# Two-layer transformer with a mixture of experts: matmuls on 128 columns, extra matmuls ahead of TensorE's waits, and weights loaded and split one phase earlier

**Trace summary.** One profiled execution on the slowest core, in us unless ns is written; L12 is line 12 of the kernel. 1 busy time (PEld: TensorE's weight loads), 2 busy tenths in 40 slices (PEclk: granted clock), 3 DMA queues, 4 the chain that ended last, 5 costly groups with the idle time before them and its releaser, 6 DMA issues. The chain is left out here.

```text
span 2708.0 us, 43742 instructions
## 1 busy us (share of the span) xinstructions
PE 2310.3 (85%) x16000; PEld 1491.2 (55%) x16000; DVE 1663.4 (61%) x2622; ACT 1205.3 (45%) x1731; POOL 865.4 (32%) x1226
## 2 busy tenths in 40 slices
PE   6758888888887799998995997878996999999952
PEld 4421221222121477775563765566775999999951
DVE  2768999999996533333763664553333666666634
ACT  1325888888887043442332333034542333333310
POOL 0441111111110022221443111006703666666556
PEclk9777999999999899999875999889997999999985
DMA  4452222222221200000233443430202222222124
GB/s 162 146 178 83 72 68 66 72 68 68 70 68 55 78 1 0 0 0 23 92 104 109 134 133 113 146 118 10 101 14 92 76 77 76 77 76 76 40 64 150
DMA packets 164917, 213.66 MB, mean 79 GB/s; under 512 B 24784, under 2 KB 123760, under 8 KB 161648
## 3 DMA queue, kind: packets, MB, share of 16 engines
q1 hardware_dynamic: 158576, 194.21, 22.1%
q0 software_dynamic: 6144, 16.79, 2.0%
HBM read 110.14 MB, written 99.61 MB: 77 GB/s over the span
## 5 line engine op out<-in xcount | busy, mean ns | idle before, releaser
L993 DVE TENSOR_REDUCE att_top<-att_ps_m 128x1 f32<-128x512 f32 x1024 | 635.6, 684 | 30.6 <-PE att_ps_m L903 29.5
L979 ACT ACTIVATE att_prob<-att_ps_s 128x1024 f32<-128x1024 f32 x512 | 502.9, 1024 | 94.1 <-PE att_ps_s L921 94.1
L903 PE MATMUL att_ps_m<-att_kx,att_qx 56*128 56x512 bf16 x1024 | 331.3, 393 | 87.4 <-DVE att_top L993 73.6
L921 PE MATMUL att_ps_s<-att_qx,att_kx 59*128 59x512 bf16 x1024 | 319.4, 387 | 2.1 <-ACT att_prob L979 1.8
L903 PEld LDWEIGHTS att_ps_m<-att_kx,att_qx 56*128 56x128 bf16 x1024 | 81.4, 93 | 421.8 <-DVE att_top L993 349.7
L2157 POOL TENSOR_TENSOR exp_hid_low<-exp_hid,exp_hid_high 128x256 fp32r<-128x256 f32 x320 | 245.5, 791 | 208.4 <-DVE exp_hid_high L2190 208.4
L933 PE MATMUL att_ps_o<-att_prob,att_v 128*32 128x512 f32 x2048 | 273.6, 606 | 0.8 <-ACT att_prob L979 0.5
L2190 DVE CAST exp_hid_high<-exp_hid 128x256 fp32r<-128x256 f32 x320 | 132.1, 424 | 135.5 <-ACT exp_hid L2120 133.8
L124 PE MATMUL exp_ps_h<-exp_x_low,exp_w_high 128*128 128x256 f32 x640 | 193.7, 303 | 2.8 <-POOL exp_w_low L2146 2.8
L2120 ACT ACTIVATE exp_hid<-exp_ps_h,exp_b 128x256 f32<-128x256 f32 x320 | 152.2, 476 | 87.7 <-PE exp_ps_h L126 80.2
L837 POOL TENSOR_TENSOR att_neg<-att_zero,att_top 128x16 f32<-128x16 f32 x64 | 14.2, 221 | 543.4 <-DVE att_top L993 543.4
(11 more groups left out here) (282 smaller groups left out, 5282.9 us busy)
## 6 DMA issues: line engine op xcount, KB each, us to landing
o_rows<-att_o SPq DMA_DIRECT2D x96, 256.0 KB, 2.2
exp_w<-in_exp_w SPq DMA_DIRECT2D x16, 1024.0 KB
att_qx<-q_parts SPq DMA_DIRECT2D x128, 112.0 KB
q_parts<-prj_parts SPq DMA_DIRECT2D x16, 768.0 KB, 3.6
att_qx<-q_parts SPq DMA_DIRECT2D x32, 384.0 KB
expert_rows<-row_zero SPq DMA_DIRECT2D x42, 256.0 KB, 3.0
exp_rows<-expert_rows SPq DMA_DIRECT2D x42, 256.0 KB
expert_out<-exp_y SPq DMA_DIRECT2D x40, 256.0 KB
```

The lines of the kernel that those rows point to most:

```text
L903: pe.matmul(bank(step)[:, :], qx[u][lo:lo + DOT, jj, q * P:(q + 1) * P], kx[u][lo:lo + DOT, :], start=True, stop=True).then_inc(s_unit, 1)
L921: mm = pe.matmul(ps_s[half][:, j % HALF, :], kx[u][lo:lo + FULL, kt * P:(kt + 1) * P], qx[u][lo:lo + FULL, j // TILES, :], start=True, sto ...
L979: act.activation(prob[:, kt % 2, HALF * half:HALF * (half + 1), :], ps_s[half][:, :, :], ACT.Exp, scale=SCALE).then_inc(s_prob, 1)
L993: dve.tensor_reduce(top[n % 2][:, col:col + 1], bank(("top", UNITS * n + m))[:, :], AX.X, ALU.max).then_inc(s_top, 1)
```

**Timings so far.**

- time, median of 3 runs: 2711.55 us (2708.44 to 2714.93)
- the profiled execution's own time: 2709.85 us
- its span in the profile: 2708.0 us
- TensorE matmul busy: 2310.3 us (85%)
- VectorE busy: 1663.4 us (61%)
- ScalarE busy: 1205.3 us (45%)
- GpSimd busy: 865.4 us (32%)
- mean granted TensorE clock: 0.921 of full speed

**Task.**

```python
def layer(x, c, wmod, attn, ffn):              # layers 0 and 1, x is (8, 512, 256)
    sa, ca, ga, sb, cb, gb = split(c @ wmod)    # c through SiLU; six vectors of 256 for each batch
    x = x + gate(ga) * attn(layernorm(x) * (1 + ca) + sa)
    return x + gate(gb) * ffn(layernorm(x) * (1 + cb) + sb)
# attn 0: 32 query heads, 8 key heads, rotary, full softmax over 512
# ffn 0:  silu(x W1) * (x W3), Walsh-Hadamard transform of 1024, W2
# attn 1: 16 query heads, 4 key heads, rotary, q and k scaled to unit length, window of 32
# ffn 1, the mixture of experts:
probs_full = softmax(xt @ gate_w)               # 8 experts
top_p, top_i = lax.top_k(probs_full, 2)
for k in range(2):
    # each expert takes at most 640 tokens of each choice, in order of the tokens
    buf = zeros((E, cap, D)).at[e, pos_c].set(xt * keep, mode='drop')
    h = gelu(einsum('ecd,edf->ecf', buf, w1) + b1)
    y = einsum('ecf,efd->ecd', h, w2) + b2
    y = y + einsum('ecr,erd->ecd', gelu(einsum('ecd,edr->ecr', buf, wd)), wu)
    out = out + y[e, pos_c] * keep * w
sh = gelu(xt @ sw1 + sb1) @ sw2 + sb2           # the shared expert, for every token
out = out + 0.2 * (sh + gelu(xt @ swd) @ swu)
```

**Change tried.** The change has four parts.

1. Small matmuls move 128 columns (120 for the lengths) instead of 1, 8 or 20: the moving operand is repeated through a broadcast access, or is the whole of `mean_of`, and only the first columns of the result are read. The modulation also waits for each layer's weights by themselves.
2. `fill` puts matmuls whose result is overwritten next ahead of waits of TensorE: one or two in each `pe_var` of the projections, one before the first `pe_wide`, and 4 to 6 at the start of the windowed attention, of both output projections, of the feed-forward block and of the experts.
3. The shared expert's weights are loaded and split in the phase of the rows, with the high and low halves of its first batch.
4. The first expert's weights are loaded and split in the phase of the shared expert, into memory that the rows of the tokens leave free once they are sent; the experts' phase loads its rows first.

```diff
@@ -118,6 +118,20 @@
...
+def repeated(x, times):
+    rows, n = x.shape
+    return x.rearrange("p (o n) -> p o n", o=1).broadcast_to([rows, times, n])
+def fill(pe, k, dst, count):
+    n = dst.shape[-1]
+    for _ in range(count):
+        pe.matmul(dst, k.mean_of[:, :], k.x[:, 0, 0:n], start=True, stop=True)
...
@@ -164,12 +179,13 @@
...
                 pe.wait_ge(s_silu, 1)
-                pe.wait_ge(s_wmod, 32)
                 for l in range(2):
+                    pe.wait_ge(s_wmod[l], 16)
                     for m in range(6 * DT):
                         for c in range(DT):
-                            mm = pe.matmul(ps_mod[:, l, m, :], wmod[:, l, c, m * P:(m + 1) * P],
-                                           cond_silu[:, l, c, :], start=(c == 0), stop=(c == DT - 1))
+                            mm = pe.matmul(ps_mod[:, l, m, :].rearrange("p (r b) -> p r b", b=B),
+                                           wmod[:, l, c, m * P:(m + 1) * P],
+                                           repeated(cond_silu[:, l, c, :], P // B), start=(c == 0), stop=(c == DT - 1))
                 mm.then_inc(s_mm, 1)
...
@@ -273,7 +289,7 @@
...
-        self.ps_wide, self.ps_var = ps(name + "_ps_wide", [P, S]), ps(name + "_ps_var", [P, QT])
+        self.ps_wide, self.ps_var = ps(name + "_ps_wide", [P, S]), ps(name + "_ps_var", [P, QT, P])
...
@@ -304,19 +320,20 @@
...
-    def pe_var(self, pe, b):
+    def pe_var(self, pe, b, fills=0):
+        wait(pe, self.s_std, b)
+        fill(pe, self.k, self.ps_var[:, :, :].rearrange("p q n -> p (q n)"), fills)
...
-        wait(pe, self.s_std, b)
...
-                mm = pe.matmul(self.ps_var[:, q:q + 1], self.sq[b % self.deep][:, c, q * P:(q + 1) * P], self.k.mean_of[:, 0:1],
+                mm = pe.matmul(self.ps_var[:, q, :], self.sq[b % self.deep][:, c, q * P:(q + 1) * P], self.k.mean_of[:, :],
...
-        act.activation(self.std[:, :], self.ps_var[:, :], ACT.Sqrt,
+        act.activation(self.std[:, :], self.ps_var[:, :, 0], ACT.Sqrt,
...
@@ -481,7 +498,8 @@
...
-                        mm = pe.matmul(ps_s[:, q, :], sq[t][0:r, q * P:(q + 1) * P], by_head[t][0:r, :],
+                        mm = pe.matmul(ps_s[:, q, 0:P // HEADS * HEADS].rearrange("p (r n) -> p r n", n=HEADS),
+                                       sq[t][0:r, q * P:(q + 1) * P], repeated(by_head[t][0:r, :], P // HEADS),
...
@@ -495,7 +513,8 @@
...
                 norm.pe_mean(pe, 0)
-                norm.pe_var(pe, 0)
+                norm.pe_var(pe, 0, 2)
+                fill(pe, k, ps_x[0][:, :], 1)
                 pe.wait_ge(s_set, 4)
...
@@ -505,7 +524,7 @@
...
                     if b + 1 < B:
-                        norm.pe_var(pe, b + 1)
+                        norm.pe_var(pe, b + 1, 1 if unit else 2)
                     product(b, 1)
...
@@ -1219,6 +1238,7 @@
...
+                fill(pe, k, bank(("top", 0))[:, :], 5)
...
@@ -1376,6 +1396,7 @@
...
+                fill(pe, k, ps_i[0][:, 0, :], 5)
...
@@ -1488,6 +1509,7 @@
...
+                fill(pe, k, ps_g[0][:, :], 4)
...
@@ -1596,6 +1621,8 @@
...
+                for dst, name in ((w1, "sw1"), (w2, "sw2")) + small:
+                    sp.dma_start(dst.ap(), ins[name]).then_inc(s_w, 16)
...
@@ -1606,6 +1633,9 @@
...
+                for n, (dst, src) in enumerate(((w1_2, w1[:, :, :]), (w2_2, w2[:, :, :]), (h2, h[:, :, batch(0)]))):
+                    pool.wait_ge(s_high, n + 1)
+                    pool.tensor_tensor(dst[1][:, :, :], src, dst[0][:, :, :].bitcast(FP32), ALU.subtract).then_inc(s_low, 1)
...
@@ -1615,7 +1645,8 @@
...
-                            mm = pe.matmul(ps_l[:, q, :], h[:, c, tile], gate_w[:, c, :], start=(c == 0), stop=(c == DT - 1))
+                            mm = pe.matmul(ps_l[:, q, :].rearrange("p (r n) -> p r n", n=E), h[:, c, tile],
+                                           repeated(gate_w[:, c, :], P // E), start=(c == 0), stop=(c == DT - 1))
...
@@ -1654,6 +1685,11 @@
...
+                    if b == 1:
+                        act.wait_ge(s_w, 16 * (2 + len(small)))
+                    if b in (1, 2, 3):
+                        dst, src = ((w1_2, w1[:, :, :]), (w2_2, w2[:, :, :]), (h2, h[:, :, batch(0)]))[b - 1]
+                        act.copy(dst[0][:, :, :], src).then_inc(s_high, 1)
...
@@ -1741,18 +1784,19 @@
...
-                for dst, name in ((w1, "sw1"), (b1, "sb1"), (wd, "swd"), (w2, "sw2"), (wu, "swu"), (b2, "sb2")):
-                    sp.dma_start(dst.ap(), ins[name]).then_inc(s_w, 16)
+                for dst, name in (("wd", "wd"), ("wu", "wu"), ("b1", "b1")):
+                    sp.dma_start(expert[dst].ap(), ins["exp_" + name][0:1].rearrange(
+                        "o p a n -> p (o a) n" if name == "wd" else "o p n -> p (o n)")).then_inc(s_small, 16)
+                sp.dma_start(expert["b2"].ap(), ins["exp_b2"][0:1, :].broadcast_to([P, D])).then_inc(s_small, 16)
+                for w, name in enumerate(("w1", "w2")):
+                    wait(sp, s_raw_low, 2 * w)
+                    sp.dma_start(raw[:, :], ins["exp_" + name][0:1].rearrange("o p a n -> p (o a n)")).then_inc(s_raw, 16)
...
-                pool.wait_ge(s_w_high, 1)
-                pool.tensor_tensor(w1_2[1][:, :, :], w1[:, :, :], w1_2[0][:, :, :].bitcast(FP32), ALU.subtract).then_inc(s_w_low, 1)
-                low_h(pool, 0, 0)
-                pool.wait_ge(s_w_high, 2)
-                pool.tensor_tensor(w2_2[1][:, :, :], w2[:, :, :], w2_2[0][:, :, :].bitcast(FP32), ALU.subtract).then_inc(s_w_low, 1)
+                pool.sem_inc(s_h_low, 1)
...
@@ -1764,6 +1808,13 @@
...
+                pool.wait_ge(s_small_high, 1)
+                pool.tensor_tensor(expert["wd_2"][1][:, :, :], expert["wd"][:, :, :], expert["wd_2"][0][:, :, :].bitcast(FP32),
+                                   ALU.subtract).then_inc(s_small_low, 1)
+                for w in range(2):
+                    for q in range(2):
+                        pool.wait_ge(s_raw_high, 2 * w + q + 1)
+                        pool.tensor_tensor(piece(w, q, 1), raw_part(q), piece(w, q, 0).bitcast(FP32), ALU.subtract).then_inc(s_raw_low, 1)
...
@@ -1807,8 +1856,7 @@
...
-                pe.wait_ge(s_w, 16 * 6)
-                one(0, 0, True)
+                one(0, 0)
...
@@ -1844,14 +1892,18 @@
...
-                split_h(0, 0)
-                act.wait_ge(s_w, 16 * 6)
-                for w, w_2 in ((w1, w1_2), (w2, w2_2)):
-                    act.copy(w_2[0][:, :, :], w[:, :, :]).then_inc(s_w_high, 1)
+                act.sem_inc(s_h_high, 1)
...
+                act.wait_ge(s_send, 16 * TOP * TT)
+                act.wait_ge(s_small, 16 * 4)
+                act.copy(expert["wd_2"][0][:, :, :], expert["wd"][:, :, :]).then_inc(s_small_high, 1)
+                act.copy(expert["wu_3"][:, :], expert["wu"][:, :]).then_inc(s_small_high, 1)
...
+                    act.wait_ge(s_raw, 16 * (u + 1))
+                    for q in range(2):
+                        act.copy(piece(u, q, 0), raw_part(q)).then_inc(s_raw_high, 1)
...
@@ -2038,9 +2092,10 @@
...
+                sp.sem_inc(s_w[0], 16 * WEIGHTS)
...
-                    load_weights(u, u)
...
+                load_weights(1, 1)
...
@@ -2092,7 +2147,9 @@
...
+                fill(pe, k, ps_h[0][:, 0:BLOCK], 4)
...
+                fill(pe, k, ps_h[0][:, 0:BLOCK], 6)
...
@@ -2130,10 +2187,8 @@
...
-                act.wait_ge(s_w[0], 16 * WEIGHTS)
-                high_small(0)
-                for piece in range(CHUNKS):
-                    high(0, piece)
+                act.sem_inc(s_small_high, SMALL)
+                act.sem_inc(s_w_high, CHUNKS)
...
@@ -2162,9 +2217,8 @@
...
-                low_small(0, 0)
-                for piece in range(CHUNKS):
-                    low(0, 0, piece)
+                pool.sem_inc(s_wd_low, 1)
+                pool.sem_inc(s_w_low, CHUNKS)
...
@@ -2284,15 +2338,27 @@
...
+        AD = 3 * RANK
+        start = (nc.sbuf_base + 31) // 32 * 32
+        h_rows = sb("moe_h_rows", [P, TT, D])
+        expert = {"halves": [nc.alloc_sbuf_tensor_at(f"exp_kept{n}", [P, DT * FF], FP32R, offset=start + 4 * n * DT * FF)
+                             for n in range(4)], "wd": sb("exp_wd_0", [P, DT, AD]), "wu": sb("exp_wu_0", [AD, D]),
+                  "b1": sb("exp_b1_0", [P, FT]), "b2": sb("exp_b2_0", [P, D]), "wu_3": sb("exp_wu_parts0", [AD, D], FP32R),
+                  "wd_2": [sb(f"exp_wd_{part}0", [P, DT, AD], FP32R) for part in ("high", "low")]}
...
-            h = first.enter_context(nc.sbuf_tensor("moe_h", [P, DT, T], FP32))
-            h_rows = first.enter_context(nc.sbuf_tensor("moe_h_rows", [P, TT, D], FP32))
-            logits = first.enter_context(nc.sbuf_tensor("moe_logits", [P, TT, E], FP32))
-            phase_rows(k, ins, h, h_rows, logits)
+            def fb(name, shape, dt=FP32):
+                return first.enter_context(nc.sbuf_tensor(name, shape, dt))
+            h, logits = fb("moe_h", [P, DT, T]), fb("moe_logits", [P, TT, E])
```

(74 more changed lines are left out.)

**Forecast.** TensorE was taken to bound the kernel by waits at phase starts and half-clock matmuls in the projections. The terms 20 + 16 + 8 + 22 + 5 - 8 - 3 = 60 us gave 2651 us, between 2626 and 2682.

**After the run.** The edit saved 3.1% of the run time.

| | before | after |
|---|---|---|
| time, median | 2710.61 us (4 runs) | 2628.24 us (2621.70 to 2628.99, 4 runs) |
| ratio, 95% interval | | 0.9689 (0.9669 to 0.9709) |
| span of the profiled run | 2708.0 us | 2626.0 us |
| TensorE matmul busy | 2310.3 us (85%) | 2288.5 us (87%) |
| VectorE busy | 1663.4 us (61%) | 1677.1 us (64%) |

The change takes 82 us off.

A forecast was written before the change was run, and what follows sets the result against it.

The forecast's parts named there:

- the projections: Projections of layers 0 and 1: fuller waits hold the clock longer, saving 10 and 12 us, 22 in the sum.
- the experts: Start of the experts: rows land first, about 8 us; splits done and faster first matmuls, 8 more; together 16 us.
- the start of the shared expert: Shared expert: starts about 18 us earlier and gains 2 more at full clock, 20 us in the sum.
- the windowed attention: Windowed attention: gains 5 us.
- VectorE binds next: Projections: halving slow TensorE time saves at most 25 and 32 us, but VectorE, busy 102 and 96 us, limits next.
- The modulation: Modulation: its 96 instructions take 20.6 us at the slow rate and would take 13 at full clock; 8 us off.
- 2 for the clock: Shared expert: 2 us gained at full clock, beside the earlier start of about 18 us.
- The moved work: Casts of the expert's weights in ScalarE's queue: add 3 us.
- a small cost there: The 128 columns cost little: 16 instructions take 2.05 us with 128 columns against 1.84 with one, at full clock.
- The output projections: Both output projections: five fills stand on the path of each and add 4 us each, 8 in all.
- The slower outcome: Projections: clock stays low, the 22 us are lost, 27 fills could add 49: 2722 us; chance of slower 0.04.

**Why the prediction was right in direction and 23 us short.**

The forecast was 2651 us, in a range of 2626 to 2682, and the kernel took 2628.24 us. **The main cause is the granted clock together with the earlier starts, and the two depend on each other.** Added to the kernel before one after the other, the 128 columns took it from 2711 to 2676 us, the weights ahead (with the modulation's wait for one layer at a time) from there to 2639, and the fills to 2628: 35, 37 and 11 us. With narrow matmuls and no fills the weights ahead gained only 6 us (2703.99 us against 2710.06), and there the columns were worth 65 (2703.99 to 2639.15). The fills were worth 11 us with 128 columns and 23 with narrow ones (2703.99 to 2680.72).

The terms of the sum missed both ways, so that the total came within 23 us is in part luck: the projections gave 12.6 us more than said, the experts 7.5, the modulation's wait 4 that was not in the sum, the start of the shared expert 5.5 less and the windowed attention 5 less.

**The projections: right mechanism, too small.** The prediction took 10 and 12 us for a better clock in the projections of layers 0 and 1 and said that VectorE binds next. Their matmuls' stretches shrank by 21.9 and 12.7 us, at a granted clock of 0.94 and 0.93 in place of about 0.78 in both. The term for layer 0 was half of what came: VectorE is busy for 108.6 of 133.1 us in the result, so it had not become the limit that the prediction stopped at. With the fills taken out the stretches were 147.5 and 180.9 us, so in layer 0 the fills give 14.4 of the 21.9, in layer 1 the columns 10.8 of the 12.7. For layer 0 the other profiles agree within some 3 us: narrow without fills 154.6 to 157.8 us in four kernels, 128 columns without fills 147.0 and 147.5, both together 133.1 and 133.2. For layer 1 they spread more, 191.7 to 198.4, then 180.9 and 187.0, then 179.0 and 180.4 us, so there the columns' part is the larger and its size is not known to better than some 6 us.

**The modulation: 8 us said, 7.9 measured, and 4 missed.** Cut at 20.3 us in the kernel after, the windows show why 96 instructions went from 20.6 to 12.7 us:

```profile
7.50:9.00 1.50, 1.45 (x7) 1.48 (x8) 0.00 (x0) 0.00 (x0) 0.00 (x0) 1.00 0.98 418
9.00:11.00 2.00, 2.00 (x11) 2.00 (x11) 0.00 (x0) 0.00 (x0) 0.00 (x0) 1.00 1.30 528
11.00:13.00 2.00, 2.00 (x19) 2.00 (x19) 0.00 (x0) 0.00 (x0) 0.00 (x0) 1.00 0.79 335
13.00:16.00 3.00, 3.00 (x30) 3.00 (x29) 0.00 (x0) 0.00 (x0) 0.00 (x0) 1.00 1.19 513
```

An instruction takes 0.21 us in the first of these windows and about 0.10 in the last two, so the rate doubles on the way; with 8 columns it stayed at 0.21 for all 20.6 us. The clock column says 1.00 from the first moment, before any record of the clock is in the trace, so the level there is read from the durations; the first record, of full speed, lies at 11.3 us. In the four profiles with 128 columns here the 96 took 12.7 to 13.8 us, as the rise came earlier or later. The other 4 us are the wait for one layer's weights in place of both, 11.6 to 7.6 us, which the sum had left out.

The Trainium skill, page "TensorE: Matmul & The Clock Gate", section "What's actually happening", says that "the default state is throttled, and activity releases the throttle". The doubling of the rate in the modulation agrees. With 8 columns the same 96 matmuls, back to back for 20.6 us, did not bring it, and the phase of the rows with narrow matmuls, which comes next, ran at 0.56 while TensorE was busy for 97% of the time; there the measurement decides.

**The shared expert's start: 20 said, 14.5 measured, on a condition that was missed.** The prediction took 18 us for the splits moved ahead and 2 for the clock. TensorE's wait there fell by 18.3 us, and the rows' phase before it grew by 3.8, so 14.5 stayed. Of these only 9.2 us are the move's: with 128 columns alone the stretch from the rows to the shared expert went from 90.5 to 85.3 us, and with the weights ahead as well to 76.1. The same move with narrow matmuls made it 16 us longer than before (106.5 against 90.5 us), with TensorE busy for 97% of the rows' 103.3 us at a clock of 0.56. With 128 columns in that phase alone it took 75.8 us. The prediction counted the columns as a small cost there and no gain; they are what lets the move pay.

**The moved work: 3 us said for one phase, 9.0 measured in another.** The prediction put 3 us on ScalarE's casts of the first expert's weights in the phase of the shared expert, and nothing on the shared expert's splits, which moved into the rows. The matmuls of the shared expert took 213.7 to 215.0 us in seven profiles with the weights ahead, 213.4 and 212.6 in the two without, so the cost there is some 2 us at most, and the 2 us for the clock do not show. The cost lies in the rows: with 128 columns they took 63.9 us without the moved work and 72.9 with it. The net growth of 3.8 us hides it, since the columns took 5.0 off the same phase. The larger part of the 9.0 us lies on VectorE and GpSimd. Timeline of the kernel after:

```profile
1728.93 4.50 POOL L1638 TENSOR_TENSOR shr_w_low<-shr_w,shr_w_high 128x2048 fp32r<-128x2048 f32 x1 [28.12 <-ACT shr_w_high L1692]
1729.27 4.72 DVE L346 TENSOR_TENSOR row_ln_diag<-ident,row_ln_rstd 128x512 f32<-128x512 f32 x1
1734.04 1.14 PE L354 MATMUL row_ln_ps_wide<-row_ln_diag,row_ones 128*128 128x512 f32 x2 [2.74 <-DVE row_ln_diag L346]
...
1744.91 1.77 PE L354 MATMUL row_ln_ps_wide<-row_ln_diag,row_ones 128*128 128x512 f32 x2 [1.94 <-DVE row_ln_diag L346]
```

The kernel before has no subtraction there, and its `row_ln_diag` takes 0.69 us:

```profile
1754.61 0.69 DVE L329 TENSOR_TENSOR row_ln_diag<-ident,row_ln_rstd 128x512 f32<-128x512 f32 x1
```

TensorE waits 2.74 and 1.94 us behind the two long subtractions, 4.7 us of the phase. The clock takes most of the rest: it is granted at 0.91 over the 72.8 us in place of 0.95 over 64.0, which is worth some 3 us, an estimate. The Trainium skill, page "SBUF — State Buffer", section "Terms", says that VectorE and GpSimd arbitrate for a pair of ports that is held for the whole instruction while the other blocks. The trace agrees: 4.72 us beside a GpSimd instruction of 4.50, 0.69 without one.

**The experts: 16 said, 23.5 measured,** from the shared expert's last matmul to the experts' last. The rows landed 7.5 us earlier (8 said). From the first block's transposes to the second's it took 9.8 us in place of 19.2, so 9.4 more (8 said): the splits are done, VectorE's cast and subtraction of the first rows take 0.43 and 0.69 us in place of 1.59 and 2.71, now that GpSimd is idle, and the matmuls run at full clock. The subtraction before and after:

```profile
2067.15 2.71 DVE L2181 TENSOR_TENSOR exp_x_low<-exp_x,exp_x_high 128x512 fp32r<-128x512 f32 x1
```

```profile
1999.69 0.69 DVE L2235 TENSOR_TENSOR exp_x_low<-exp_x,exp_x_high 128x512 fp32r<-128x512 f32 x1
```

Another 6.6 us come in small steps over the 40 blocks and were in no theory; the last section has most of them.

**The windowed attention: 5 said, 0 measured.** From the projections' last matmul to the attention's last took 233.2 us before and 233.1 after. Its five fills end 2.2 us ahead of the first useful matmul, but TensorE then waits 2.1 to 2.2 us at a time for GpSimd's `att_parts` in the first groups, and the granted clock over the 39 us from the end of the projections is 0.62. That these waits lose the early clock again is read from the order of events and was not tested.

**The output projections: a cost, as said.** The prediction added 4 us to each for its five fills. They cost 4.5 and 1.1 us of the phases, which took 44.5 and 46.6 us without them against 49.0 and 47.7. The total was 2627.92 us without these fills, which the runs cannot tell from 2628.24.

**The slower outcome** that the prediction named was a clock that stays low in the projections. It did not come about there. The phase of the rows, where the prediction had no such term, was where it could: 31 us lay on it.

**What to carry to other kernels.**

A gain from an earlier start is only as good as the clock of the phase that takes over the work: look at the granted clock of every phase, not at TensorE's busy share, since a phase here was 97% busy at 0.56. And look at the durations where the trace has no record of the clock yet, as in the first 56 us here. Where small matmuls hold their 128 weights anyhow, moving 128 columns instead of 1 or 8 cost nearly nothing here (1.95 us against 1.85 for 16 instructions at full clock) and kept the clock. Fills paid in front of short waits inside a loop (14.4 us in the projections of layer 0) and cost up to 4.5 us of their 7.1 where all that TensorE waits for had arrived; and work moved to GpSimd should not run beside two-input VectorE instructions on the critical path.

**What the runs showed of the hardware.**

- The low clock could last under full work. With the weights ahead and narrow matmuls the clock stayed at 0.5 from about 1750 to 1849 us, through most of the phase of the rows and into the shared expert, over back-to-back matmuls of 1, 8, 128 and 512 columns. In the same phase of the kernel before the clock fell twice for 6.8 us and came back. With 128 columns it came back each time. What decides between the two with narrow matmuls is open: with ScalarE's casts moved to the end of the phase it was usually gone (eight of ten runs at 2674 to 2688 us, two at 2712) but not ruled out.
- The columns cost little even where TensorE is the limit. The gate logits take 1.95 us for 16 instructions on 128 columns in the kernel after, and 1.85 us on 8 columns in the kernel with the small matmuls narrow again and the fills kept:

```profile
1729.35 1.95 PE L1648 MATMUL row_ps_l<-row_gate_w,moe_h 128*128 128x128 f32 x16
```

```profile
1761.73 1.85 PE L1648 MATMUL row_ps_l<-row_gate_w,moe_h 128*128 128x8 f32 x16
```

- Where the halves of the weights lie changed the time of a block of steady matmuls by 2%. The first expert's halves sit in another part of memory now, and with them every second expert's. Groups by form in the kernel after, from 2180 to 2220 us, where one expert ends and the next begins (the second number after the bar is the mean in ns):

```profile
L138 PE MATMUL exp_ps_y<-exp_kept,exp_hid_high 128*128 128x256 f32 x30 | 8.3, 277 | 0.0
L138 PE MATMUL exp_ps_y<-exp_w_low,exp_hid_high 128*128 128x256 f32 x21 | 5.9, 283 | 0.0
```

A block of an expert on `exp_kept` takes 12.9 us in place of 13.2, some 5.7 of the 6.6 us over the phase. The kernel with the weights ahead alone has the same 12.9 us, the one with the columns alone has 13.2 throughout. The reason was not tested.
